# Gates of a delta-rule layer computed during the projection and kept in DRAM, and one wait of the state update dropped

## What was changed

The gates are computed in 32 of the projection steps, 4 to 19 and 77 to 92: in each, one pair of heads and one sequence, in two halves of 512 tokens, both through bank 6. They are stored in a new DRAM tensor, and the loop over chunks loads them with the rows of the residual, issued two chunks ahead. The gates leave the loop. VectorE's update of the state no longer waits for the output products with the new values.

```diff
+    gate_steps = ([u for u in range(GATES_AT + 3, FIRST)] + [u for u in range(FIRST + E * PACE + 1, ALL)])[:HP * B]
+    FIRST_GATES = FIRST - GATES_AT - 3
...
+        gate_out = [t[:].rearrange("p n h -> p (n h)") for t in (dx, softplus)]
...
         @block.sync   (front)
+            def store_gate(n, half):
+                hp, b = divmod(n, B)
+                sp.wait_ge(gated_ready, 2 * n + half + 1)
+                sp.dma_start(dram["gate"][hp * P:(hp + 1) * P, b * T + half * 512:b * T + (half + 1) * 512],
+                             gate_out[n % 2][:, half * 512:(half + 1) * 512]).then_inc(gated_out[n % 2], 16)
             for u in range(ALL):
...
+                n = gate_part(u + 2)
+                if n is not None:
+                    store_gate(n, 0)
                 sp.wait_ge(qkv_ready, u + 1)
                 sp.dma_start(dram["qkv"][...], act_out[:, u % NBUF, :]).then_inc(stored[u % NBUF], 16)
+                if n is not None:
+                    store_gate(n, 1)
...
         @block.tensor   (front)
+            def gate_half(n, half):
+                hp, b = divmod(n, B)
+                if n == 0 and half == 0:
+                    pe.wait_ge(wgo_in, 48)
+                    pe.wait_ge(cum_used, 2)
+                elif n == FIRST_GATES and half == 0:
+                    pe.wait_ge(oe_ready, E)
+                    pe.wait_ge(gated_ready, 2 * n)
+                else:
+                    pe.wait_ge(gated_ready, 2 * n + half)
+                mm(ps[6][:], wg[:, hp * P:(hp + 1) * P], xT[:, b * T + half * 512:b * T + (half + 1) * 512],
+                   start=True, stop=True).then_inc(gated_ps, 1)
...
             for u in range(ALL):
+                n = gate_part(u)
+                if n is not None:
+                    gate_half(n, 0)
...            (the two projection matmuls)
+                if n is not None:
+                    gate_half(n, 1)
...
         @block.scalar   (front)
+            def gate_half(n, half):
+                hp = n // B
+                act.wait_ge(gated_ps, 2 * n + half + 1)
...
+                if n >= 2 and half == 0:
+                    act.wait_ge(gated_out[n % 2], n // 2 * 32)
+                nc.scalar.activation(gate_out[n % 2][:, half * 512:(half + 1) * 512], ps[6][:], ACT.Silu,
+                                     bias=bg[:, hp:hp + 1]).then_inc(gated_ready, 1)
             for u in range(ALL + 2):
+                n = gate_part(u)
+                if n is not None:
+                    gate_half(n, 0)
                 first_tap(u) ... silu(u - 2), squares
+                if n is not None:
+                    gate_half(n, 1)
...
         @block.sync   (stream)
                 for h in range(2):
                     sp.dma_start(row_in[head[h], j % 2, :], rows(dram["res"], j, h)).then_inc(row_here[j % 2], 16)
+                    sp.dma_start(gate[:, j % 2, h, :, :], dram["gate"][:, tok(2 * j + h)].rearrange("(h p) t -> p h t", p=P)).then_inc(row_here[j % 2], 16)
...
-                if c % 2 == 0 and ok(c):
-                    load_rows(c // 2)
+                if c % 2 == 1 and ok(c + 1):
+                    load_rows((c + 1) // 2)
...
         @block.tensor   (stream)
-                if f - LATE >= 1:
-                    pe.wait_ge(gate_ready, 4 * ((f - LATE - 2) // B + 1))
...
-            def gates(c, f):
-                t = tau(c)
-                pe.wait_ge(p_ready, min(f + 1, NCH))
-                pe.wait_ge(m_ready, min(f + 1, NCH))
-                for j in range(4):
-                    if j >= 2:
-                        pe.wait_ge(gate_ready, 4 * t + j - 1)
-                    for i in range(2):
-                        hp = 2 * j + i
-                        last = mm(ps[6 + j % 2][:, i * B * CK:(i + 1) * B * CK], wg[:, hp * P:(hp + 1) * P],
-                                  xT[:].rearrange("p (b t) -> p b t", b=B)[:, :, t * CK:(t + 1) * CK], start=True, stop=True)
-                    last.then_inc(gate_ps, 1)
...
-                if ok(c) and bat(c) == 1:
-                    gates(c, f)
...
         @block.scalar   (stream)
-            def gates(c):
...
-                        last = fn(gate[:, hp, :, :], ps[6 + j % 2][...], ACT.Silu, bias=bg[:, hp:hp + 1])
-                    last.then_inc(gate_ready, 1)
...
         @block.gpsimd   (stream)
             def gated(c):
                 pool.wait_ge(yc_ready, c + 1)
-                pool.wait_ge(gate_ready, 4 * (tau(c) + 1))
+                j = c // 2
+                pool.wait_ge(row_here[j % 2], 64 * (j // 2 + 1))
...
-                if ok(c - 1) and bat(c - 1):
+                if ok(c - 1):
                     gated(c - 1)
                 old_state(c), values(z + 1)
-                if ok(c - 1) and bat(c - 1) == 0:
-                    gated(c - 1)
...
         @block.vector   (stream)
             def new_state(c):
                 dve.wait_ge(s_ps, c + 1)
                 dve.wait_ge(stg_ready, c + 1)
-                dve.wait_ge(y_ps, c + 1)
                 d.tensor_tensor(st[:, bat(c), :, :], st_g[:], by_hp(S_BANK), ALU.add).then_inc(s_ready, 1)
```

More of the change, by code:

```diff
@@ L94, in front @@
         rows_out = sb("rows_out", [P, 2, CT, D])
-        w_in, taps_in, moe_w_in = sems["w_in"], sems["taps_in"], sems["moe_w_in"]
+        w_in, taps_in, moe_w_in, wgo_in = [sems[n] for n in ("w_in", "taps_in", "moe_w_in", "wgo_in")]
         proj_ps, tap_ready, conv_chain, conv_ready = sem("proj_ps"), sem("tap_ready"), sem("conv_chain"), sem("conv_ready")
@@ L98, in front @@
         stored = [sem(f"stored{i}") for i in range(NBUF)]
-        pads, swap_ps, n2_ready, logs, scales = sem("pads"), sem("swap_ps"), sem("n2_ready"), sem("n2_logs"), sem("scales")
+        pads, swap_ps, n2_ready, logs = sem("pads"), sem("swap_ps"), sem("n2_ready"), sem("n2_logs")
         put_done, b1_ps, b1_ready = sem("put_done"), sem("b1_ps"), sem("b1_ready")
@@ L106, in front @@
         res_ready, res_out = sem("res_ready"), sem("res_out")
+        gated_ps, gated_ready, gated_out = sem("gated_ps"), sem("gated_ready"), [sem("gated_out%d" % i) for i in range(2)]
         raw = hidden[0:AROWS].rearrange("p a k t -> p (a k t)")[:, 0:S]
@@ L164, in front, with gate_part @@
         half_expert = next(e for e in range(E) if FIRST + e * PACE + 5 > norm_at[HALF_KEYS - 1])
+        wg, bg = big["wg"], big["bg"]
+        def gate_part(u):
+            return gate_steps.index(u) if u in gate_steps else None
         block = c2.enter_context(nc.Block())
@@ L206, in _ @@
             sp.wait_ge(res_out, 16 * NG)
+            for i in range(2):
+                sp.wait_ge(gated_out[i], HP * B // 2 * 32)
             sp.wait_ge(ab_out, 16 * 4)
@@ L338, in banks_free @@
                         pe.wait_ge(counted, 1)
+                        pe.wait_ge(gated_ready, 2 * FIRST_GATES)
                 elif part == 1:
@@ L472, in gate_logs @@
                     nc.scalar.activation(ab[:, g * 512:(g + 1) * 512], raw[0:3 * H, g * 512:(g + 1) * 512], ACT.Sigmoid).then_inc(ab_ready, 1)
+            def gate_half(n, half):
+                hp = n // B
+                act.wait_ge(gated_ps, 2 * n + half + 1)
+                if n == 0 and half == 0:
+                    act.wait_ge(wgo_in, 48)
+                    act.wait_ge(logs_ready, 2)
+                if n >= 2 and half == 0:
+                    act.wait_ge(gated_out[n % 2], n // 2 * 32)
+                nc.scalar.activation(gate_out[n % 2][:, half * 512:(half + 1) * 512], ps[6][:], ACT.Silu,
+                                     bias=bg[:, hp:hp + 1]).then_inc(gated_ready, 1)
             for u in range(ALL + 2):
+                n = gate_part(u)
+                if n is not None:
+                    gate_half(n, 0)
                 if u < ALL:
@@ L491, in _ @@
             act.wait_ge(n2_ready, 3)
-            nc.scalar.activation(c_now[:], c_now[:], ACT.Exp).then_inc(scales, 1)
-            act.wait_ge(scales, 1)
+            nc.scalar.activation(c_now[:], c_now[:], ACT.Exp).then_inc(logs, 1)
+            act.wait_ge(logs, 3)
         @block.vector
@@ L743, in stream @@
         yc = sb("yc", [P, HP, CK])
-        gate = sb("gate", [P, HP, B, CK])
+        gate = sb("gate", [P, 2, 2, HP, CK])
         yg = sb("yg", [P, 2, HP, CK])
-        wg, wo, bg = big["wg"], big["wo"], big["bg"]
+        wo = big["wo"]
         row_in, row_out = sb("row_in", [P, 2, D]), sb("row_out", [P, 2, D])
@@ L759, in stream @@
          vt_ps, nvc_ready, nv_ready, rows_ready, inv_chain, back_ready, x11_ready, d1_ps, gt_ready, d2_ps, x12_ready,
-         z0_ps, r_ready, w_ps, w_ready, um_ready, s_ps, stg_ready, s_ready, y_ps, yc_ready, gate_ps, gate_ready, yg_ready,
+         z0_ps, r_ready, w_ps, w_ready, um_ready, s_ps, stg_ready, s_ready, y_ps, yc_ready, yg_ready,
          o_ps, o_ready) = [sem(n) for n in (
@@ L763, in stream @@
              "vt_ps nvc_ready nv_ready rows_ready inv_chain back_ready x11_ready d1_ps gt_ready d2_ps x12_ready "
```

(12 more changed lines are left out.)

## The computation

```python
xn = _layernorm(x)                       # x: 4 x 1024 x 128
q, k, v = silu(causal_conv(xn @ W.T))    # one each for q, k, v: 1024 channels, 16 heads of 64, 4 taps
k = k / max(norm(k), 1e-12)
alpha, beta = sigmoid(xn @ Wa.T + ba), sigmoid(xn @ Wb.T + bb)
def step(S, xs):                         # for each of 1024 tokens
    v_old = einsum('bhij,bhj->bhi', S, kt)
    dS = (vt - at * v_old) outer kt
    S = clip(at * S + bt * dS, -5.0, 5.0)
    return S, einsum('bhij,bhj->bhi', S, qt)
g = silu(xn @ Wg.T + bg)                 # the gates: 1024 channels for each token
attn = (y * g) @ Wo.T
ffn = moe(xn)                            # 8 experts of 512, two for each token, capacity 640
return x + attn + ffn
```

## Baseline

| | |
|---|---|
| median of 3 runs | 1470.74 us (1467.52 to 1472.29) |
| profiled execution, its own time | 1477.16 us |
| its span | 1475.6 us, granted clock 0.93 |
| busy, PE / DVE / ACT / POOL | 1251.3 / 1185.5 / 867.2 / 631.3 us |
| share of the span, PE / DVE / ACT / POOL | 85% / 80% / 59% / 43% |
| hardware DMA queue | 119.65 MB, 30.2% of 16 engines' span |
| first and last gate matmul | at 598.0 and 1415.2 us |
| last first tap of the projection | at 476.2 us |

### Its profile

One profiled execution on the slowest core, in us unless ns is written; L12 is line 12 of the kernel. 1 busy time (PEld: TensorE's weight loads), 2 busy tenths in 40 slices (PEclk: granted clock), 3 DMA queues, 4 the chain that ended last, 5 costly groups with the idle time before them and its releaser, 6 DMA issues.

```text
span 1475.6 us, 58230 instructions
## 1 busy us (share of the span) xinstructions
PE 1251.3 (85%) x25618; PEld 1037.5 (70%) x25618; DVE 1185.5 (80%) x1829; ACT 867.2 (59%) x1751; POOL 631.3 (43%) x632
## 2 busy tenths in 40 slices
PE   4774999988867277999999999999999999999881
PEld 2432665665534266889889889889889889888781
DVE  5898789888999569788788788778778788788715
ACT  3474667666755354666675666666665666664430
POOL 3376000000177253545555555555555555554320
PEclk9699899999997597999999999999999999999985
DMA  9263334333458642323323333333333333331100
GB/s 299 54 203 131 132 118 159 149 118 140 161 180 137 159 87 47 71 51 73 73 60 65 71 66 66 64 67 64 66 68 63 65 67 64 66 70 34 29 8 4
DMA packets 250785, 135.39 MB, mean 92 GB/s; under 512 B 213875, under 2 KB 231546, under 8 KB 250496
## 3 DMA queue, kind: packets, MB, share of 16 engines
q1 hardware_dynamic: 244576, 119.65, 30.2%
q0 software_dynamic: 5952, 11.97, 4.6%
HBM read 68.78 MB, written 64.49 MB: 90 GB/s over the span
## 4 chain that ended last, share of the span: by engine, by line
PE 52%; ACT 6%; DVE 5%; issue 3%; POOLq 0%; POOL 0%; ACTq 0%; DVEq 0%
PE PS L863 8%; PE PS L988 5%; PE PS L946 4%; PE PS L846 4%; PE PS L964 4%; PE PS L956 4%; PE PS L926 4%; PE PS L889 4%; PE PS L936 4%; PE PS L875 3%; PE PS L910 3%; PE PS L902 3%; PE PS L977 2%; ACT gam L1055 2%; DVE prod L1227 2%
## 5 line engine op out<-in xcount | busy, mean ns | idle before, releaser
L624 DVE SCALAR_TENSOR_TENSOR conv<-PS,taps,conv 128x1023 f32<-128x1023 f32 (+2 forms) x288 | 363.4, 1280 | 41.9 <-ACT conv L428 35.0
L377 PE MATMUL PS<-xT,w_qkv 128*128 128x512 f32 x384 | 208.5, 672 | 63.3 <-DVE conv L624 50.6
L377 PEld LDWEIGHTS PS<-xT,w_qkv 128*128 128x128 f32 x384 | 75.1, 211 | 152.5 <-DVE conv L624 75.4
L1180 POOL TENSOR_TENSOR nv<-nv,k_norm 128x512 f32<-128x512 f32 x64 | 66.9, 1045 | 235.8 <-ACT nv L1062 235.8
L428 ACT ACTIVATE conv<-PS,taps 128x1024 f32<-128x1024 f32 x96 | 106.5, 1109 | 76.3 <-PE PS L377 75.0
L1229 DVE TENSOR_REDUCE rows_x<-prod 128x2 f32<-128x2 f32 (+18 forms) x304 | 130.9, 431 | 10.5
L863 PE MATMUL PS<-kq 64*64 64x128 f32 x2048 | 130.6, 279 | 2.8 <-DVE pT L1287 2.1
L438 ACT ACTIVATE act_out<-conv,conv_bias 128x1024 f32<-128x1024 f32 x96 | 110.1, 1146 | 34.0 <-DVE conv L624 30.2
L1169 POOL TENSOR_TENSOR kg<-kq,gb 128x512 f32<-128x512 f32 x64 | 83.9, 1311 | 105.8 <-PE PS L964 99.9
L1055 ACT ACTIVATE gam<-PS,neg_cum 128x64 f32<-128x64 f32 x512 | 111.7, 329 | 16.7 <-PE PS L852 13.4
L1195 POOL TENSOR_TENSOR yg<-yc,gate 128x512 f32<-128x512 f32 x64 | 81.2, 1268 | 87.6 <-issue 53.1
(11 more groups left out here) (220 smaller groups left out, 3031.3 us busy)
## 6 DMA issues: line engine op xcount, KB each, us to landing
qkv_scratch<-act_out SPq DMA_DIRECT2D x96, 512.0 KB, 2.7
kq<-qkv_scratch SPq DMA_DIRECT2D x128, 256.0 KB, 4.0
v_in<-qkv_scratch SPq DMA_DIRECT2D x64, 256.0 KB, 5.3
moe_in<-zero SPq DMA_DIRECT2D x8, 320.0 KB, 6.7
rows_in<-moe_in POOLq DMA_DIRECT2D x8, 320.0 KB, 4.4
moe_out<-rows_out POOLq DMA_DIRECT2D x8, 320.0 KB, 3.1
res<-in_x SPq DMA_DIRECT2D x8, 256.0 KB, 7.0
w<-in_w SPq DMA_DIRECT2D x1, 2048.0 KB, 14.9
```

Source lines behind the costliest of these rows:

```text
L377: last = mm(ps[2 * (u % 3) + half][:], w[:, a, hp * P:(hp + 1) * P], xT[:, b * T + half * 512:b * T + (half + 1) * 512], start=True, stop= ...
L624: d.scalar_tensor_tensor(out=out, in0=pair_of(u)[:, 0:T - s], scalar=taps[:, hp, a, TAPS - 1 - s:TAPS - s], in1=out, op0=ALU.mult, op1=ALU ...
```

## A guess before measuring

The prediction took TensorE to bound the kernel from 800 to 1200 us. Its terms summed to 1471 - 87 + 16 + 10 = 1410 us; it forecast 1405 us, the VectorE allowance being probably generous, range 1385 to 1430.

## Measured

The edit cost 1.6% of the run time.

The changed kernel took 1492.13 us in the median of four runs (1487.91 to 1501.20), against 1469.13 us (1466.30 to 1472.29) for the kernel before: a ratio of 1.0164, 95% interval 1.0111 to 1.0217. It is slower by 1.6%. The profiled execution spans 1489.4 us, against 1475.6.

What follows compares the result with a forecast made beforehand.

Steps and rivals of the forecast that it cites:

- 87 us: Loop over chunks: the gates take 5.5 us of TensorE's time a round, sixteen rounds, and all 87 us leave.
- 16 for VectorE and the last rounds: Loop: 1 us a round taken off, as VectorE comes near to being bound and the last rounds are latency chains: 16 us.
- the dropped wait is worth nothing: State update in the loop: the new state starts a little earlier, but VectorE then waits for the keys; nothing counted.
- the gate loads cost nothing in the loop: Loop: loads raise the DMA share of 0.32 by about a third of itself, issued two chunks ahead; nothing charged.
- 0.3 us a step, 10 us: Projection, 32 steps: two added matmuls and ScalarE operations each; charge for bank delaying first tap and stores delaying fetches.
- The prediction's own sentence for the other side: Projection: single gate bank ties TensorE and ScalarE, 2.5 us lost per step (80 us), ending at 1480 us; slower: chance 0.03.

## Looking back

### Why the prediction was wrong

Main cause: in 32 projection steps the gates' one PSUM bank ties TensorE and ScalarE into a round trip that lasts 5.7 us and more, where VectorE had set a pace of 3.8 us. The projection ends 88 us later, most of it for this, and the 74 us that the loop and what follows gain don't pay that back. Shown: with half of the gates computed and nothing but the place of their matmuls changed, ahead of or behind the projection's, the kernel took 1527.1 or 1411.7 us.

Point by point:

- That moving the gates out of the loop is worth 87 us less 16 for VectorE and the last rounds, 71 us, was right in size: 69.7 us from the first state update to the last, 73.9 from the last first tap to the end. That the 16 us fit is luck, as the trace bears out neither reason for them. Nearly all that is missing from 87 us is missing in the middle of the loop: twelve rounds, from the ninth state update to the fifty-seventh, took 610.7 us instead of 659.4, 4.1 us a round less where the gates had cost 5.5. And VectorE, though busier (356 of 400 us, against 328), did not take over: it waits 33 of these 400 us for ScalarE and TensorE, while TensorE waits for no engine that the trace shows. Where the 1.4 us a round go stays open.
- That the dropped wait is worth nothing, as VectorE then waits for the keys, was right. Put back into the changed kernel, it made the loop 778.7 us instead of 777.8; the whole kernel took 1499.5 us instead of 1492.1, but in the profiled executions the difference arose ahead of the loop, where the wait has no part. From 800 to 1200 us VectorE waits 19.2 us for the keys without it, and with it 11.2 us for the keys and 7.3 for the output products.
- That the gate loads cost nothing in the loop was right: the DMA share rose from 0.32 to 0.44, and from 800 to 1200 us no engine shows a wait for a gate.
- The step that failed is the charge for the projection, "0.3 us a step, 10 us". It measured 88 us, 2.75 us a step. The prediction took the added work to overlap with what was there, as busy shares left room (ScalarE 20.6 of 40 us); it named the bank handed to and fro as a delay of the first tap, but put it into the 0.3 us without adding it up. A busy share says how much work fits in, not how long a chain of waits is that runs once a step. Its links were to be had from the trace of before and the diff: copy 0.6, gate matmuls 1.0, projection 1.9, first tap 1.1, SiLU 1.1, together 5.7 us, against VectorE's 3.8. The changed kernel's plain turn measured 5.72.
- The prediction's own sentence for the other side named this tie of TensorE and ScalarE through one bank, with 2.5 us a step and 1480 us, and gave it a chance of 0.03. The mechanism was seen and its chain never summed.

What the excess of 88 us is made of can be read in part. Up to 10 us are one wait: the first gate matmul stands ahead of a projection and waits until sums of the decays, which the projection doesn't need, are read out of the gates' bank. 13 us come back where the experts' rows were waited for before. The rest is the round trip: at full clock 5.72 - 3.83 = 1.9 us a step, about 1 us more where a square stands in it, and more where TensorE runs at its lower clock; what the clock alone costs was not measured apart. Taking the SiLU and the square out of the round trip, by moving one copy, gave back 45 us of the 88 (1444.3 us in all), and the plain turn came to 4.68 us.

TensorE's clock is part of the loss: in the round trip TensorE idles in every step, its granted clock from 437 to 485 us is 0.79 of full, and the same pair of gate matmuls takes 1.12 us at 2.4 GHz and 2.07 at 1.2. The Trainium skill, "TensorE: Matmul & The Clock Gate", section "A second HAM failure mode: psum-queue depth-cycling", tells of a kernel that cycles through PSUM banks and in which TensorE "micro-idles between MM groups frequently enough" for its clock to swing between the two levels. The trace agrees: gate matmuls of both durations, and a granted clock of 0.79 between the levels, though here one bank is handed to and fro.

What stays open: how fast all the gates would be in the projection with no such round trip. The run that breaks it computes half of them. In the run with the one copy moved, TensorE itself is busy 49 of 57 us in the first stretch, and ScalarE waits 23.5 us for gate stores in the second, so a part of the cost would stay.

### What to carry to other kernels

Work that moves into "idle" engine time through a single buffer adds a loop of waits: follow it through every engine's program order, from one use of the buffer to the next, add up its links, and compare that with the pace of the engine that sets the time; busy shares don't show it. In an in-order queue, put new work behind what the bounding engine waits for: the place of one matmul pair was worth 115 us here. And price a wait where it stands: one that blocks a queue blocks everything behind it, as the 10 us ahead of the first step with gates.

### What was not expected of the hardware

Less work made the kernel slower. With one of the two gate matmul pairs and one of the two copies left out and the round trip kept, the time rose from 1492 to 1527 us: TensorE idled more, the granted clock from 83 to 140 us fell from 0.96 to 0.71, and a matmul pair that took 1.12 us took 2.05. With the same half left out and the round trip broken, the granted clock in that stretch was 0.99. So it was not the smaller work alone: TensorE had less to do in a loop of waits that it was part of, and the loop grew longer.
